# Reordering work at three places of a four-layer model kernel: gates, chunk recurrence, attention with routed experts

**Trace summary.** How to read it: one execution, slowest core, us unless ns; L and a number is a source line. 1 busy time by engine, 2 the same in 40 slices (tenths; PEclk the granted TensorE clock), 3 DMA queues, 4 the chain that set the end, 5 groups by cost and what they waited for, 6 DMA issues and landing times. The chain is left out here.

```text
span 2728.4 us, 34949 instructions
## 1 busy us (share of the span) xinstructions
PE 2030.6 (74%) x10364; PEld 1054.7 (39%) x10364; DVE 1898.3 (70%) x2507; ACT 1413.5 (52%) x2504; POOL 1373.6 (50%) x995
## 2 busy tenths in 40 slices
PE   2587887978878767757665888863568888888777
PEld 1233332333333324325433666651224454444222
DVE  6199999999999995781467777765645545555652
ACT  1467776777767753614234433331346555655544
POOL 2199998899998991031034666643341101102452
PEclk9898998999989897878776888875679899999877
DMA  1244444444454450001300000003132323222111
GB/s 33 75 149 143 155 145 154 148 140 150 145 156 145 147 157 20 0 1 62 107 0 1 0 0 0 0 24 86 53 104 79 87 59 99 78 59 79 39 39 30
DMA packets 147097, 214.74 MB, mean 79 GB/s; under 512 B 30858, under 2 KB 58404, under 8 KB 146340
## 3 DMA queue, kind: packets, MB, share of 16 engines
q1 hardware_dynamic: 142868, 204.72, 25.0%
q0 software_dynamic: 4096, 8.40, 1.2%
HBM read 193.91 MB, written 23.86 MB: 80 GB/s over the span
## 5 line engine op out<-in xcount | busy, mean ns | idle before, releaser
L516 PE MATMUL ps<-m_hC,ident 128*128 128x512 f32 x1024 | 510.2, 642 | 135.6 <-DVE m_hC L798 135.6
L714 POOL TENSOR_TENSOR m_dBx<-m_du,m_rowB 128x1024 f32<-128x1024 f32 x256 | 604.1, 2388 | 6.7 <-DMA m_rowB<-bc_rows 6.2
L2452 DVE TENSOR_REDUCE a_mx<-ps 128x2 f32<-128x1024 f32 (+2 forms) x320 | 352.3, 1117 | 225.4 <-PE ps L2123 139.1
L2317 ACT ACTIVATE a_pT<-ps 128x512 f32<-128x512 f32 (+2 forms) x640 | 320.4, 553 | 307.1 <-PE ps L2145 276.1
L640 ACT ACTIVATE ps<-m_delta,m_A 128x512 f32<-128x512 f32 x512 | 339.7, 685 | 120.3 <-DVE m_h L789 119.3
L516 PEld LDWEIGHTS ps<-m_hC,ident 128*128 128x128 f32 x1024 | 201.9, 205 | 429.0 <-issue 229.5
L2598 POOL TENSOR_SCALAR_AFFINE_SELECT a_pT<-a_pT 128x512 f32<-128x512 f32 x128 | 81.3, 636 | 505.5 <-ACT a_pT L2317 504.8
L789 DVE TENSOR_TENSOR_SCAN m_h<-ps,m_carry,m_dBx 128x512 f32<-128x512 f32 x256 | 311.2, 1266 | 9.0 <-ACT ps L640 9.0
L789 DVE TENSOR_TENSOR_SCAN m_h<-ps,m_dBx 128x512 f32<-128x512 f32 x256 | 295.9, 1206 | 18.8 <-ACT ps L640 18.2
L798 DVE TENSOR_TENSOR m_hC<-m_h,ps 128x1024 f32<-128x1024 f32 x176 | 214.9, 1221 | 23.8 <-ACT ps L650 8.0
L724 POOL TENSOR_TENSOR m_hC<-m_h,m_rowC 128x1024 f32<-128x1024 f32 x80 | 194.6, 2432 | 71.9 <-DVE m_h L789 71.6
(11 more groups left out here) (359 smaller groups left out, 3901.5 us busy)
## 6 DMA issues: line engine op xcount, KB each, us to landing
m_rowB<-bc_rows SPq DMA_DIRECT2D x256, 256.0 KB, 4.4
m_rowC<-bc_rows SPq DMA_DIRECT2D x256, 256.0 KB, 4.1
a_w<-in_L3f_w1T SPq DMA_DIRECT2D x39, 256.0 KB, 2.6
a_w<-in_L3f_w2T SPq DMA_DIRECT2D x39, 256.0 KB, 3.4
qk_parts<-a_part SPq DMA_DIRECT2D x24, 256.0 KB
expert_rows<-in_zero_rows SPq DMA_DIRECT2D x39, 128.0 KB, 2.6
a_xs<-expert_rows SPq DMA_DIRECT2D x39, 128.0 KB, 2.2
expert_out<-a_y SPq DMA_DIRECT2D x39, 128.0 KB, 3.2
```

The costliest lines, as they stand in the source:

```text
L516: mm = pe.matmul(ps[:, bankY + c, :], k.ident[:], hC[:, n % NBUF, c, :], start=False, stop=n % NS == NS - 1)
L714: pool.tensor_tensor(dBx[:, n % NBUF], du[:, i % 2, :, chunk(i, x)], rowB[:, n % 4, :].unsqueeze(1).to_broadcast([P, HALF, CH]), ALU.mult) ...
L2317: act.activation(dst, src, ACT.Exp).then_inc(t_read, 1)
L2452: dve.tensor_reduce(mx[:, c % 2, :, es[0]:es[0] + len(es), t, x // CH], src, AX_X, ALU.max)\
```

**Timings so far.**

| | before |
|---|---|
| time, median of 3 (lowest to highest) | 2722.14 us (2718.7 to 2728.56) |
| the profiled execution's own time, and its span | 2730.16 us, 2728.4 us |
| busy share of the span: TensorE, VectorE, ScalarE, GpSimd | 74%, 70%, 52%, 50% |
| norm block of layer 2 | about 1315 to 1339 us of the span |
| gates block | 1348 to about 1468 us |
| chunks block | about 1468 to 1788 us |
| attention and experts block of layer 3 | about 1820 us to the end |
| granted TensorE clock in 1600 to 1650 us, 2200 to 2247 us, 2624 to 2680 us | 0.89, 0.96, 0.67 of full |

**Task.**

```
x = x + L0_attn(norm(x)) + L0_ffn(norm(x))     # two mamba scans; experts by counts
x = x + L1_attn(norm(x)) + L1_ffn(norm(x))     # binary attention; local experts
x = x + L2_attn(norm(x)) + L2_ffn(norm(x))     # below; ternary linear
x = x + L3_attn(norm(x)) + L3_ffn(norm(x))     # causal softmax attention, 16 heads of 8; top 2 of 8 experts

def L2_attn(u):                                # 4 heads of 64, state 128
    z, x, B, C, dd_dt, dd_A, trap, angles = split(u @ W_in.T)
    dt = softplus(dd_dt + dt_bias); adt = min(-softplus(dd_A), -1e-4) * dt
    theta = cumsum(angles * dt, axis=1)
    B = rope(rmsnorm(B) * B_norm_w + B_bias, theta)
    C = rope(rmsnorm(C) * C_norm_w + C_bias, theta)
    lam = sigmoid(trap); g = exp(adt)
    for t:                                     # scan over 1024 steps
        bx = x_t outer B_t
        h = g * h + dt * (lam * bx + (1 - lam) * g * bx_prev)
        y_t = h @ C_t
    return ((y + D_param * x) * silu(z)) @ W_out.T

def L3_ffn(x):
    p, e = top_k(softmax(x @ router_w.T), 2)   # p normalised
    return sum over e of p_e * (gelu(x @ w1[e].T + b1[e]) @ w2[e].T + b2[e])
```

**Modification.**

- Gates: the issue of the 39 transfers of zero rows moves from the norm block ahead of the gates into the gates block. B and C take turns in three pairs of banks instead of two; the 16 matmuls and activations for z go between the second and third group instead of behind the eighth; the angle products are 8 operations instead of 16; the sums for cum, end and shift use other banks and come behind z.
- Chunks: ScalarE scales the triangles (`ta`) ahead of the copy `xn` that waits for the output matmuls, and takes the exponent `ebc` ahead of the three copies; VectorE forms `argument` right behind `rotate`, and adds the output of a chunk to x in the step after (`accept`). Two steps of the loop are unrolled.
- Layer 3: batches 1, 2 and 3 are projected in slots 1, 5 and 9 in seven parts, one for each group, instead of in slots 0 and 1; ScalarE does this between the exponents. Parts are stored as they come. Scatters go one behind each score unit in slots 0 and 1 and a few in each group of slot 2 (before: 24, 16, and 24 with 10 at one place); gathers go one or two in each group (before: 1 or 2 with 7 and 3 at two places).

The core of the diff; "..." marks what is left out.

```diff
-        half = lambda u: k.ps[:, 2 * (u % 2):2 * (u % 2) + 2, :].rearrange("p a n -> p (a n)")
+        first_bank = lambda u: (0, 2, 6)[u % 3]
+        half = lambda u: k.ps[:, first_bank(u):first_bank(u) + 2, :].rearrange("p a n -> p (a n)")
         eight = lambda x: x.rearrange("p (g n) -> p g n", n=P)
-        th_bank = lambda c: (c + 4) % CPB
+        th_bank = lambda c: (4, 5, 0, 1, 2, 3, 4, 5)[c]
+            @block.sync
+            def _(sp):
+                for kt in range(NTILE):
+                    sp.dma_start(k.rows[kt * NSLOT:(kt + 1) * NSLOT, :], k.ins["zero_rows"]).then_inc(k.rows_zero, 16)
+
-                    if u >= 2:
-                        when(pe, V, f"bcn{u - 2}")
+                    if u >= 3:
+                        when(pe, V, f"bcn{u - 3}")
+                    if u == 2:
+                        when(pe, A, "sm3")
                     for t in range(4):
                         j = u * 4 + t
-                        mm = pe.matmul(k.ps[:, 2 * (u % 2) + t // 2, t % 2 * 2 * P:t % 2 * 2 * P + 2 * P],
+                        mm = pe.matmul(k.ps[:, first_bank(u) + t // 2, t % 2 * 2 * P:t % 2 * 2 * P + 2 * P],
...
-
-                when(pe, V, "adt")
-                when(pe, A, "sm3")
-                T.done(pe.matmul(k.ps[:, 4, 0:NT * H2], k.triu[:], flat(L["adt"][:]), start=True, stop=True), "cum")
-                T.done(pe.matmul(k.ps[:, 5, 0:NT * H2], k.ones[:], flat(L["adt"][:]), start=True, stop=True), "end")
-
-                when(pe, V, "q")
-                when(pe, G, "qz")
-                pe.matmul(k.ps[:, 6, 0:NT * H2], L["shift"][:], flat(q[:, 0:NT, :]), start=True, stop=False)
-                T.done(pe.matmul(k.ps[:, 6, 0:NT * H2], L["corner"][:], flat(q[:, 1:NT + 1, :]), start=False, stop=True),
-                       "shift")
-                for u in range(2 * early, groups):
-                    x(u)
-                when(pe, V, "v")
                 for n in range(2 * NCH):
                     if n >= 2:
                         when(pe, A, f"z{n - 2}")
                     i, c = n // 2, n % 2
-                    T.done(pe.matmul(k.ps[:, 6 + c, :], winT[:, Z0 + c * P:Z0 + c * P + P], k.xnT[:, i * CH:i * CH + CH],
+                    T.done(pe.matmul(k.ps[:, 4 + c, :], winT[:, Z0 + c * P:Z0 + c * P + P], k.xnT[:, i * CH:i * CH + CH],
                                      start=True, stop=True), f"z{n}")

+                when(pe, V, "adt")
+                when(pe, A, f"z{2 * NCH - 1}")
+                T.done(pe.matmul(k.ps[:, 4, 0:NT * H2], k.triu[:], flat(L["adt"][:]), start=True, stop=True), "cum")
+                T.done(pe.matmul(k.ps[:, 5, 0:NT * H2], k.ones[:], flat(L["adt"][:]), start=True, stop=True), "end")
+
...
-                        when(pe, A, f"z{2 * NCH - 4 + c}")
-                    if c == 4:
-                        when(pe, V, f"bcn{groups - 1}")
+                    if c in (2, 4):
+                        when(pe, V, f"bcn{groups - 3 + c // 2}")
+                    if c == 6:
+                        when(pe, V, "r10")
...
-                for u in range(early, groups):
+                for u in range(early, 2 * early):
                     square(u)
-                    deviation(u)
+                for n in range(2 * NCH):
+                    when(act, T, f"z{n}")
+                    i, c = n // 2, n % 2
+                    A.done(act.activation(L["zs"][:, c, i * CH:i * CH + CH], k.ps[:, 4 + c, :], ACT.Silu), f"z{n}")
                 when(act, T, "end")
                 A.done(act.activation(L["cend"][:], small(k.ps[:, 5, 0:NT * H2]), ACT.Exp), "eend")
                 when(act, V, "wb")
                 A.done(act.activation(L["wb"][:], L["wb"][:], ACT.Exp), "ewb")
-                for n in range(2 * NCH):
-                    when(act, T, f"z{n}")
-                    i, c = n // 2, n % 2
-                    A.done(act.activation(L["zs"][:, c, i * CH:i * CH + CH], k.ps[:, 6 + c, :], ACT.Silu), f"z{n}")
+                for u in range(early, groups):
+                    if u >= 2 * early:
+                        square(u)
+                    deviation(u)
...
-                for c in range(0, CPB, 2):
-                    pick = lambda x: x.rearrange("p (b c) n -> p b c n", b=B)[:, :, c:c + 2]
-                    for b in range(B):
-                        ins = dve.tensor_tensor(ang[:, c:c + 2, b].rearrange("p c (h a) -> p c h a", h=H2),
-                                                pick(sm[:, :, 3 * H2:])[:, b].unsqueeze(2).to_broadcast([P, 2, H2, NANG]),
-                                                pick(dt)[:, b].unsqueeze(3).to_broadcast([P, 2, H2, NANG]), ALU.mult)
-                    V.done(ins, f"ang{c}")
+                for c in range(CPB):
+                    pick = lambda x: x.rearrange("p (b c) n -> p b c n", b=B)[:, :, c]
+                    V.done(dve.tensor_tensor(ang[:, c].rearrange("p b (h a) -> p b h a", h=H2),
+                                             pick(sm[:, :, 3 * H2:]).unsqueeze(2).to_broadcast([P, B, H2, NANG]),
+                                             pick(dt).unsqueeze(3).to_broadcast([P, B, H2, NANG]), ALU.mult), f"ang{c}")
...
+                when(dve, T, "shift")
+                step(dve.tensor_copy(L["v"][:], small(k.ps[:, 4, 0:NT * H2])), "v")
+                step(dve.tensor_tensor(w1[:], L["v"][:], L["wdiag"][:], ALU.add), "w1")
+                when(dve, A, "eend")
                 step(dve.tensor_tensor(L["wb"][:], small(k.ps[:, 5, 0:NT * H2]), L["cum"][:], ALU.subtract), "wb")
-                when(dve, T, "shift")
-                step(dve.tensor_copy(L["v"][:], small(k.ps[:, 6, 0:NT * H2])), "v")
-                step(dve.tensor_tensor(w1[:], L["v"][:], L["wdiag"][:], ALU.add), "w1")
...
-            with eng.Fori(0, NT // 2 - 1) as i:
+            for n in range(2):
+                step(n + 2, n + 1, n, n)
+            with eng.Fori(1, NT // 2 - 1) as i:
...
-                def rotate(c, u):
+                def accept(c):
+                    when(dve, BT, "out", c)
+                    x = k.x_tm[:, ds(c, 1), :].rearrange("p a n -> p (a n)")
+                    BV.done(dve.tensor_tensor(x, x, k.ps[:, outb, 0:D], ALU.add), "x")
+
+                def rotate(c, u, done):
...
+                    if done is not None:
+                        accept(done)
...
                 def step(r, s, b, u):
+                    done = None if b is None or isinstance(b, int) and b == 0 else b - 1
                     if r is not None:
-                        rotate(r, u)
+                        rotate(r, u, done)
+                        argument(r, u)
+                    elif done is not None:
+                        accept(done)
                     if s is not None:
                         when(dve, SA, "cF", s)
                         when(dve, RA, "ebc", s)
                         when(dve, BT, "y", s - 2)
                         SV.done(dve.tensor_tensor(cFe[:, 1 - u], cF[:], ebc[:, 1 - u], ALU.mult), "cFe")
-                    if r is not None:
-                        argument(r, u)
...
-                    if b is not None:
-                        when(dve, BT, "out", b)
-                        x = k.x_tm[:, ds(b, 1), :].rearrange("p a n -> p (a n)")
-                        BV.done(dve.tensor_tensor(x, x, k.ps[:, outb, 0:D], ALU.add), "x")

                 pipeline(step, dve)
+                accept(NT - 1)
...
-                    if s is not None:
-                        when(act, BT, "out", s - 2)
-                        SA.done(act.copy(xns[:, 1 - u, :], k.xnT[:, ds(s * P, P)]), "xn")
                     if r is not None:
                         when(act, RT, "cum", r - 1)
                         for hd in range(H2):
                             t = act.activation(ta[:, hd, :], k.triu[:], ACT.Copy, scale=L["adt"][:, ds(r, 1), hd])
                         RA.done(t, "ta")
+                    if s is not None:
+                        when(act, BT, "out", s - 2)
+                        SA.done(act.copy(xns[:, 1 - u, :], k.xnT[:, ds(s * P, P)]), "xn")
+                    if r is not None:
+                        when(act, RT, "cum", r)
+                        when(act, SV, "cFe", r - 2)
+                        RA.done(act.activation(flat(ebc[:, u]), k.ps[:, cum, :], ACT.Exp), "ebc")
                     if s is not None:
                         when(act, ST, "trB", s)
                         when(act, ST, "st", s - 1)
@@ -1632,9 +1651,6 @@
                         SA.done(act.copy(flat(cF[:]), k.ps[:, trC, :]), "cF")
                         SA.done(act.copy(xs[:, 1 - u, :], k.ps[:, xb, 0:DI2]), "x")
                     if r is not None:
-                        when(act, RT, "cum", r)
-                        when(act, SV, "cFe", r - 2)
-                        RA.done(act.activation(flat(ebc[:, u]), k.ps[:, cum, :], ACT.Exp), "ebc")
                         when(act, RV, "arg", r)
                         when(act, SV, "Q", r - 2)
...
```

(157 more changed lines are left out.)

**Outcome.** The kernel now needs 3.9% less time.

| | before | after |
|---|---|---|
| time, median (lowest to highest) | 2724.11 us (2718.7 to 2735.24), 10 runs | 2615.95 us (2611.34 to 2636.36), 9 runs |
| ratio, with its 95% interval | | 0.9608 [0.9585, 0.9631] |
| profiled execution's own time, and its span | 2730.16, 2728.4 | 2615.16, 2613.2 |
| granted TensorE clock, mean of the span | 0.865 | 0.883 |

What follows compares the result with a forecast made beforehand. Three changed blocks run one behind the other, held by waits between engines, so gains add: 8 + 20 + 35 + 30 - 16 + 5 = 82 us, giving 2640 us, range 2590 to 2690.

Steps and rivals of the forecast that it cites:

- Chunks: Chunk loop: triangles scaled first remove TensorE's wait of about 1.74 us a step, at most 54 us; 35 us counted.
- The start of the gates: Border before the gates block: moving SyncE's issue of 39 zero-row transfers frees about 8 us.
- Gates inside: End of the gates block: z done in TensorE's earlier gap lets the angles start sooner, 20 us.
- The feared in-order wait: Gates: z might hold back cum and then the norms, eating the gain; part of the case near 2740 us.
- Head of layer 3: Layer 3 before slot 3: two projections leave slots 0 and 1, scatters spread; slot 3 starts about 30 us sooner.
- Projections in slots 5 and 9: Layer 3: projections land where TensorE is busy 41.8 of 47 us; a cost of 8 us each, 16 in all.
- Paced gathers: Last slots of layer 3: gathers spread out give about 5 us.
- The forecast other side: Gates, chunks, layer 3: new waits or a lower clock eat gains, ending near 2740 us; chance of slower 0.04.

**Why the prediction was right in its direction and short by 26 us.**

The forecast was 2640 us, 82 us less than before; it came to 2615.95, 108 less, inside the range. The main cause is the chunk recurrence, 48.0 of the 115.2 us between the two traces: TensorE no longer stands for ScalarE's scaled triangles (50.7 us of such waits at 58 matmuls before, none after). In second place stands layer 3 with 42 net (36.3 in its head, 19.5 in its tail, 13.9 given back in between), then the gates with 25.

- **Chunks, forecast 35, measured 48.0.** The mechanism was as forecast: TensorE stood for ScalarE's scaled triangles, because ScalarE first waited for output matmuls before a copy that nobody needed so soon. The kernel before with triangles first, and no other edit, took 2696.96 us where the kernel before took 2734.44 on that chip: -37 us. The new order of VectorE alone gave 5 us (ratio 0.9980 [0.9965, 0.9995]); in the traces 31.5 and 5.1 apart make 48.0 together, because each removes the wait that the other leaves. The term was mis-sized in the step where I took TensorE's 1.74 us of idle time a step as all that could go, and cut it because VectorE's 7.7 us of work a step seemed close. The step went from 10.14 to 8.61 us, with VectorE busy 7.9 of it. Only 0.78 us of the 1.53 was TensorE's idle time (1.71 to 0.93 a step); the other 0.75 was its busy time (8.43 to 7.68; busy time over the windows 1480 to 1780 and 1450 to 1710 us, by the steps in them). That part is the granted clock, which rose from 0.89 to 0.95 over the stage: it stood at half for 2.3 us of a step before and for 0.8 us after, and weighed with the clock the busy time of a step is 7.3 us in both kernels. It fell most on the matmuls behind the wait: the triangle matmuls went from 936 to 705 ns, twice a step, and the eight transposes behind them from 321 to 290 ns, together 0.71 us. So the removed wait gave about as much again through the clock, which the forecast had not counted.
- **The start of the gates, forecast 8, measured 8.1.** The block began 8.76 us after the norm's last copy, since SyncE was issuing 39 zero-row transfers at 0.65 us each; it begins 0.29 us after it now. Inside the gates block the same issues end 66 us before the block does.
- **Gates inside, forecast 20, measured 17.1.** The forecast had z and the angles follow one another at the end of the block. VectorE's first angle operation came 79.3 us after the start, with a wait of 16.81 us for TensorE's products in front of it, and comes 62.2 after it without one; what follows takes 29.4 us in both. The third pair of banks is not the reason: with two pairs the gates took 94.0 us against 91.6. That it is z's place, and not the merged products or the moved sums, is argued from the wait that went and was not run apart. The feared in-order wait, z holding back cum, did not eat the gain.
- **Head of layer 3, forecast 30, measured 36.3, the larger part from the spread.** I had the expert tiles come sooner because two projections left slots 0 and 1 *and* the scatters spread, without a share for each. With the scatters put back into bursts of 24, 16 and 10 the head took 186.0 us instead of 164.8, and the kernel 0.9666 of the time before instead of 0.9608, some 16 us. The other 15 us of the head came with the bursts in place; of the two projections that left, one put back cost 3 to 6 us there and saved 8.8 in slot 5, and the time stayed (0.9616). My reading that the tiles only wait for the last scatter was too weak: while GpSimd issues indirect transfers back to back, one each 1.27 us, TensorE's signals to VectorE and ScalarE come late, and VectorE stood up to 10.1 us at a time.
- **Projections in slots 5 and 9, forecast 16, measured 7.3 + 8.8 = 16.1.** These two slots took 48.7 and 47.2 us and take 56.0 each; TensorE's busy time in them rose from 43.1 and 41.5 to 48.2 and 48.3. The other slots between gained 2, so the middle gave back 13.9. That the sum came out to 0.1 us is luck.
- **Paced gathers, forecast 5, measured 5 to 20.** One slot with gathers, slot 14, went from 52.0 to 41.5 us (38.2 in a second trace) and back to 51.8 with the gathers in bursts. The tail went from 209.5 to 190.0 and 197.6 us in two executions of the changed kernel, and to 204.5 with two pairs of banks in the gates, which do not touch it. Timed, the bursts cost 7 us, with an interval that holds zero. Part of what the slots save is lost in some executions in the last stretch, at a granted clock of 0.60 instead of 0.81. Why the clock differs there is open.

So the waits that ended in the gates and the chunks were named rightly; the 20 of the gates, the 30 of the head, the 5 of the gathers and the 8 of a projection stood without a working, and where they came near it is in part luck. Between the traces the surplus is 33 us: 13 in the chunks, 14 in the tail, 6 in the head, 2 in the middle, less 3 in the gates (the medians, 26, are nearer, because the profiled execution of before was 6 us over its median). The forecast other side, 2740 us, needed new waits that ate the gains; TensorE's largest new wait in the chunks is 1.2 us a step, for VectorE.

**What to carry to other kernels.**

Order the instructions of an in-order engine by who waits for them: an instruction that waits for the end of a pipeline step belongs behind those that start the next one, and both engines that feed the critical one have to be put in order, as half of it gave 31.5 of 48 us and the other half 5. Do not issue indirect transfers in a row from GpSimd beside work that is on the path; spread out, they cost the same on GpSimd (63 us for 64), and bursts cost the kernel 16 us for the scatters, and for the gathers 7 us that are not clear of the noise. When a wait goes, look at the granted clock and the duration of the matmuls behind it too, not at the idle time alone.

**What the runs showed of the hardware that was not expected.**

- Beside a row of indirect transfers by GpSimd, TensorE's signals come late, and VectorE and ScalarE stand until they come: 10.1 us behind 16 scatters, 3.1 and 4.4 us behind 7 gathers. VectorE went on at 1859.64 us, at a raise of TensorE's semaphore (the counter by which VectorE waits for it), 13.2 us after the modelled end of the matmuls it waited for. In the nine traces, over layer 3's large block up to its last gathers, 17 to 44 of 1121 to 1162 raises came over 1 us after the modelled end of TensorE's last matmul ahead of them; every one of them lies between 1 us ahead of an indirect transfer and 4 us behind one, though nearly three quarters of all raises or more lie elsewhere. Whether the matmuls ended late or only their signals did, and what held them up, remains open. Each transfer occupies GpSimd 0.96 us, 0.30 us apart. The Trainium skill, in "DMA: Bandwidth & Descriptors", section "SWDGE vs HWDGE vs iDMA", says that a GpSimd core computes the descriptors of such transfers in software; the 0.96 us of GpSimd for each agree with that. The Trainium skill, in "Runtime: NRT & Kernel Launch", section "Instruction fetch mechanics", says that engines fetch instructions through a DMA queue of their own, at a cost that is mostly hidden. That VectorE's stall of 10.1 us was such a fetch is unlikely by the trace: none of that queue's packets falls in its last 6.6 us, from 1853 us on.
- The last stretch of one and the same kernel was granted 0.81 of TensorE's clock in one execution and 0.60 in another, with 45.3 and 56.4 us of TensorE's busy time for the same work. The engine had been about three quarters busy ahead of it in both (36.1 and 36.0 of 50 us).
- The matmul of a scaled triangle got shorter as the wait ahead of it went: 936 ns at 50.7 us of waiting (58 matmuls, granted clock 0.89 over the stage), 878 at 50.6 (0.90), 765 at 21.1 (0.94), 705 without (0.95), while a group in the middle of the step stayed at 285 or 286 ns in all four kernels, at full clock. It is the clock that does it and hardly the wait itself: in the kernel before, behind the same wait, a pair took 2.07 us at a granted clock of 0.50 (1.2 GHz) and 1.12 us at 1.00 (2.4 GHz), and in the changed kernel, without a wait, 1.91 us at 0.50 and 1.12 at 1.00. Over the 58 triangle matmuls the granted clock was 0.68 on average before and 0.90 after. The rows of the kernel before:

```profile
1557.80 2.07 PE L1653 MATMUL ps<-c_triu_adt,ones 128*128 128x512 f32 x2 [1.76 <-ACT c_triu_adt L1624]
1568.48 1.12 PE L1653 MATMUL ps<-c_triu_adt,ones 128*128 128x512 f32 x2 [1.74 <-ACT c_triu_adt L1624]
```

And the windows of these two pairs (window, length, busy time of PE and PEld, granted clock, DMA share, GB/s):

```profile
1557.80:1559.90 2.10, 2.07 (x2) 0.49 (x2) 0.50 0.00 0
1568.48:1569.60 1.12, 1.12 (x2) 0.29 (x2) 1.00 0.00 0
```
